# Weighted additions held back until the next correction, in a register loop of four state dimensions

**Trace summary.** The page is one execution under the profiler, slowest core; times in us unless marked ns, Lnnn a source line. Parts: engine busy times, 40 slices in busy tenths (PEclk is TensorE's granted clock), DMA queues, the critical chain, the costliest instruction groups (busy, mean ns, idle before and its releaser), DMA issues. The chain is left out here.

```text
span 3523.5 us, 32402 instructions
## 1 busy us (share of the span) xinstructions
PE 2780.9 (79%) x10134; PEld 1389.2 (39%) x10146; DVE 1917.7 (54%) x3721; ACT 1364.7 (39%) x1993; POOL 937.7 (27%) x606
## 2 busy tenths in 40 slices
PE   2048888999999899999878876683999999288317
PEld 1024444555555444444344452252333333066203
DVE  6556532222222366565554459113777777589686
ACT  1023333111111156666544420242677877343003
POOL 0014663000000000000123320303799999200005
PEclk6568999999999989999978879896999999699558
DMA  2011121000000064555300030111000000100001
GB/s 53 0 31 43 49 59 32 0 0 0 0 0 0 25 143 141 148 137 146 94 1 1 0 99 0 36 52 46 15 1 1 10 1 1 33 1 1 2 0 31
DMA packets 107458, 126.08 MB, mean 36 GB/s; under 512 B 22283, under 2 KB 60300, under 8 KB 107052
## 3 DMA queue, kind: packets, MB, share of 16 engines
q1 hardware_dynamic: 105260, 120.13, 12.8%
q0 software_dynamic: 2048, 4.20, 0.4%
HBM read 108.55 MB, written 14.16 MB: 35 GB/s over the span
## 5 line engine op out<-in xcount | busy, mean ns | idle before, releaser
L2507 PE MATMUL dots_x<-all_xt,delta_wE 128*128 128x512 f32 x768 | 366.8, 614 | 3.5 <-DVE dots_g L2602 2.0
L2492 POOL TENSOR_TENSOR dots_pr<-dots_g 128x512 f32<-128x512 f32 (+2 forms) x96 | 305.7, 3206 | 55.0 <-DVE dots_g L2602 47.3
L1046 DVE SCALAR_TENSOR_TENSOR attn_sim<-attn_sc,attn_mask 128x512 f32<-128x512 f32 (+3 forms) x256 | 125.8, 491 | 317.0 <-PE attn_sc L972 313.8
L972 PE MATMUL attn_sc<-attn_q,attn_xb 128*128 128x512 f32 (+3 forms) x768 | 295.0, 486 | 0.0
L983 PE MATMUL attn_op<-attn_sim,attn_v 128*128 128x512 f32 (+3 forms) x768 | 295.0, 486 | 0.0
L1332 DVE TENSOR_TENSOR grp_h<-grp_sq,grp_cb 128x512 f32<-128x512 f32 x256 | 176.6, 692 | 189.3 <-ACT grp_sq L1220 170.6
L1160 PE MATMUL grp_po<-grp_h,grp_down 128*128 128x512 f32 x512 | 265.1, 600 | 5.8 <-DVE grp_h L1332 5.8
L1152 PE MATMUL grp_ph<-all_xt,grp_up 128*128 128x512 f32 x512 | 263.3, 597 | 0.5 <-ACT grp_sg L1236 0.5
L2599 DVE TENSOR_TENSOR dots_m<-dots_x,dots_sg 128x512 f32<-128x512 f32 x256 | 173.7, 688 | 137.9 <-PE dots_x L2507 131.8
L1214 ACT ACTIVATE grp_r<-grp_ph 128x512 f32<-128x512 f32 x272 | 162.4, 597 | 183.4 <-PE grp_ph L1152 181.7
L2507 PEld LDWEIGHTS dots_x<-all_xt,delta_wE 128*128 128x128 f32 x768 | 136.3, 191 | 234.9 <-issue 139.7
(11 more groups left out here) (624 smaller groups left out, 4784.5 us busy)
## 6 DMA issues: line engine op xcount, KB each, us to landing
grp_cb<-grp_combine SPq DMA_DIRECT2D x512, 128.0 KB, 3.1
mix_cb<-top_weights SPq DMA_DIRECT2D x64, 256.0 KB, 3.2
cap_xs<-cap_zero SPq DMA_DIRECT2D x7, 320.0 KB, 5.6
experts_xe<-cap_xs SPq DMA_DIRECT2D x7, 320.0 KB, 3.2
all_x<-in_L_attn_x_dram SPq DMA_DIRECT2D x4, 512.0 KB, 5.2
cap_w<-in_L_ffn_W_dram SPq DMA_DIRECT2D x1, 2048.0 KB, 8.8
cap_ys<-experts_yo SPq DMA_DIRECT2D x8, 256.0 KB, 2.3
delta_h<-all_xn SPq DMA_DIRECT2D x1, 2048.0 KB
```

What stands on the lines that cost most here:

```text
L972: nc.tensor.matmul(sc[k % SC][:, 0:w], xb[:, m * P:(m + 1) * P], q[:, par, n0:n0 + w], start=True, stop=True).then_inc(s_mm, 1)
L2492: nc.gpsimd.tensor_tensor(slot[w % SLOTS][:, at:at + n], a_, b_, ALU.mult).then_inc(pool_ready, 1)
L2507: nc.tensor.matmul(bank(n, sh)[:], wE[:, 1 - k % 2, a, sh], XTj[:, k // 2, par::2], start=True, stop=True).then_inc(u_mm, 1)
```

**Starting point.**

| What | Value |
|---|---|
| Time, median of 3 | 3527.23 us |
| The profiled execution, its time and its span | 3525.25 us, span 3523.5 us |
| Busy share of PE, DVE, ACT, POOL | 79%, 54%, 39%, 27% |
| Corrections run (L680, L681, L683, L686, each on one chunk) | 28, all from 48.9 to 173.5 us, that is in batch 0 |
| Groups of four skipped whole (L761), of 128 | 112: 16 in batch 0, all 32 in each of the batches 1 to 3 |
| Groups of four entered (L759) | 16, all in batch 0 |
| Idle DVE ahead of the first addition of y (L767), 4 times | 12.8, 28.2, 20.9 and 28.9 us |
| Register work of one mask load (L750): load, address arithmetic, assertion | 0.302, 0.183, 0.023 us |
| PE busy from 48 to 174 us | 5.23 us of 126 |
| PE busy from 187 to 280, 280 to 370, 370 to 460 us | 50.04 of 93, 78.33 of 90, 75.06 of 90 us |

**Reference program.**

```python
def step(h, x_t):
    h = jnp.clip(h * A[None] + x_t[:, :, None] * Bm[None], -10.0, 10.0)
    y = jnp.einsum('bid,id->bi', h, C)
    return (h, y)
A = -jnp.clip(jnp.exp(A_log), -10.0, -0.01)
out_f = _ssm_scan(x_ssm, A, B_mat, C_mat, reverse=False)
out_b = _ssm_scan(x_ssm, A, B_mat, C_mat, reverse=True)
out = (out_f + out_b) * 0.5 * jax.nn.silu(gate)
return jnp.einsum('bli,di->bld', out, out_proj_w)
```

**Change tried.** The addition of a correction to G (`stt`) is no longer issued after its own scan. Its position and weight are kept in two registers, and it is issued when the next correction has been found, just before that one's bounds are computed; a last one follows the pass. At the first, a zero weight is added. The wait for the scan thus moves behind the bit tests and the load of the next position. Semaphores `traced` (one a dimension) and `bounded` (two) replace `fix` (three) in the pass of single chunks. In both passes the four groups of four bits become a loop of four turns over one body: the mask is shifted right in a register and its low four bits are tested. Two small memsets at the start clear the extra weight and a part of q.

```diff
-                def correct(b, k, d, many):
-                    n = k * DS + d
-                    done = (many * NSEG * DS + n) * 3
-                    if many:
-                        steps, lead = SEQ, 0
-                        sk = S_flat[:, bass.ds(k * ROW + LEAD, SEQ)]
-                        gk = G_flat[:, bass.ds(k * SEQ, SEQ)]
-                    else:
-                        steps, lead = WINDOW, LEAD
-                        at = dve.value_load(places[0:1, bass.ds(n, 1)], min_val=0, max_val=SEQ - CHUNK)
-                        sk = S_flat[:, bass.ds(k * ROW + at, WINDOW)]
-                        gk = G_flat[:, bass.ds(k * SEQ + at, CHUNK)]
+                last_at = nc.alloc_register(mybir.EngineType.DVE, "last_at")
+                last_n = nc.alloc_register(mybir.EngineType.DVE, "last_n")
+
+                def apply_last():
+                    g_at = dve.snap(last_at, min_val=0, max_val=NSEG * SEQ - CHUNK)
+                    n_at = dve.snap(last_n, min_val=0, max_val=NSEG * DS)
+                    gk = G_flat[:, bass.ds(g_at, CHUNK)]
+                    return stt(gk, q[:, LEAD:WINDOW, 1], nCBS_all[:, bass.ds(n_at, 1)], gk, ALU.mult, ALU.add)
+
+                def correct_chunk(b, n, k):
+                    at = dve.value_load(places[0:1, bass.ds(n, 1)], min_val=0, max_val=SEQ - CHUNK)
+                    dve.wait_ge(traced[b], n + 1)
+                    apply_last().then_inc(bounded[b], 1)
+                    sk = S_flat[:, bass.ds(k * ROW + at, WINDOW)]
                     L = limS[:].rearrange("p k d -> p (k d)")[:, bass.ds(n, 1)]
-                    w = nCBS[:].rearrange("p k d -> p (k d)")[:, bass.ds(n, 1)]
-                    ts(d1[:, 0:steps, 0], sk, -1.0, L, ALU.mult, ALU.add)
-                    ts(d1[:, 0:steps, 1], sk, L, None, ALU.add).then_inc(fix[b], 1)
+                    ts(d1[:, 0:WINDOW, 0], sk, -1.0, L, ALU.mult, ALU.add)
+                    ts(d1[:, 0:WINDOW, 1], sk, L, None, ALU.add).then_inc(bounded[b], 1)
+                    dve.wait_ge(bounded[b], 2 * n + 2)
+                    nc.vector.tensor_tensor_scan(q[:, 0:WINDOW].rearrange("p t a -> p (t a)"), d0[:, 0:WINDOW].rearrange("p t a -> p (t a)"),
+                                                 d1[:, 0:WINDOW].rearrange("p t a -> p (t a)"), 0.0, ALU.mult, ALU.min).then_inc(traced[b], 1)
+                    dve.reg_mov(last_at, k * SEQ + at)
+                    dve.reg_mov(last_n, n)
+
+                def correct_row(b, n, k):
+                    done = n * 3
+                    sk = S_flat[:, bass.ds(k * ROW + LEAD, SEQ)]
+                    gk = G_flat[:, bass.ds(k * SEQ, SEQ)]
+                    L = limS[:].rearrange("p k d -> p (k d)")[:, bass.ds(n, 1)]
+                    w = nCBS_all[:, bass.ds(n, 1)]
+                    ts(d1[:, :, 0], sk, -1.0, L, ALU.mult, ALU.add)
+                    ts(d1[:, :, 1], sk, L, None, ALU.add).then_inc(fix[b], 1)
                     dve.wait_ge(fix[b], done + 1)
-                    nc.vector.tensor_tensor_scan(q[:, 0:steps].rearrange("p t a -> p (t a)"), d0[:, 0:steps].rearrange("p t a -> p (t a)"),
-                                                 d1[:, 0:steps].rearrange("p t a -> p (t a)"), 0.0, ALU.mult, ALU.min).then_inc(fix[b], 1)
+                    nc.vector.tensor_tensor_scan(q[:].rearrange("p t a -> p (t a)"), d0[:].rearrange("p t a -> p (t a)"),
+                                                 d1[:].rearrange("p t a -> p (t a)"), 0.0, ALU.mult, ALU.min).then_inc(fix[b], 1)
                     dve.wait_ge(fix[b], done + 2)
-                    stt(gk, q[:, lead:steps, 1], w, gk, ALU.mult, ALU.add).then_inc(fix[b], 1)
+                    stt(gk, q[:, :, 1], w, gk, ALU.mult, ALU.add).then_inc(fix[b], 1)
...
                 def corrections(b):
-                    dve.sem_inc(apart, 1)
-                    for many in range(2):
+                    def rows(which, body, skip):
                         with dve.Fori(0, NSEG) as k:
-                            mask = dve.value_load(masks[0:1, many, bass.ds(k, 1)], min_val=0, max_val=2 ** DS - 1)
-                            for quad in range(DS // QUAD):
-                                with dve.If((mask & (((1 << QUAD) - 1) << (quad * QUAD))) > 0):
-                                    for d in range(quad * QUAD, (quad + 1) * QUAD):
-                                        with dve.If((mask & (1 << d)) > 0):
-                                            correct(b, k, d, many)
+                            mask = dve.value_load(masks[0:1, which, bass.ds(k, 1)], min_val=0, max_val=2 ** DS - 1)
+                            with dve.Fori(0, DS // QUAD) as quad:
+                                four = dve.snap((mask >> (quad * QUAD)) & ((1 << QUAD) - 1), min_val=0, max_val=(1 << QUAD) - 1)
+                                with dve.If(four > 0):
+                                    for d in range(QUAD):
+                                        with dve.If((four & (1 << d)) > 0):
+                                            body(b, k * DS + quad * QUAD + d, k)
                                         with dve.Else():
-                                            dve.sem_inc(fix[b], 3)
+                                            skip(1)
 
                                     dve.sem_inc(apart, 1)
                                 with dve.Else():
-                                    dve.sem_inc(fix[b], 3 * QUAD)
+                                    skip(QUAD)
+
+                    def skip_chunks(n):
+                        dve.sem_inc(traced[b], n)
+                        dve.sem_inc(bounded[b], 2 * n)
+
+                    dve.sem_inc(traced[b], 1)
+                    dve.reg_mov(last_at, 0)
+                    dve.reg_mov(last_n, NSEG * DS)
+                    rows(0, correct_chunk, skip_chunks)
+                    dve.wait_ge(traced[b], NSEG * DS + 1)
+                    apply_last().then_inc(bounded[b], 1)
+                    dve.wait_ge(bounded[b], 2 * NSEG * DS + 1)
+                    rows(1, correct_row, lambda n: dve.sem_inc(fix[b], 3 * n))
 
                 def gated(b):
                     dve.wait_ge(pj_used, 8 * b + 8)
-                    dve.wait_ge(fix[b], 2 * NSEG * DS * 3)
+                    dve.wait_ge(fix[b], NSEG * DS * 3)
```

More of the change, by code:

```diff
@@ L268, in mixer_and_top2 @@
         decay = s.sb("decay", [P, 1])
-        limS, nCBS = (s.sb(n, [P, NSEG, DS]) for n in ("limS", "nCBS"))
+        limS = s.sb("limS", [P, NSEG, DS])
+        nCBS_all = s.sb("nCBS", [P, NSEG * DS + 1])
+        nCBS = nCBS_all[:, 0:NSEG * DS].rearrange("p (k d) -> p k d", d=DS)
         d0 = s.sb("d0", [P, SEQ, 2])
@@ L314, in mixer_and_top2 @@
             "reach_ready", "most_ready", "out_mm", "x_added", "vector_chain", "apart"))
-        fix = [s.sem(f"fix{b}") for b in range(BATCH)]
+        fix, bounded, traced = ([s.sem(f"{n}{b}") for b in range(BATCH)] for n in ("fix", "bounded", "traced"))
         gates_in, w1_in, w2_in, stats_done, var_ready, std_ready, xn_ready = (s.sem(n) for n in (
@@ L835, in _ @@
                     c.link(nc.vector.tensor_copy(nCBS[:, dr * CT:(dr + 1) * CT], nCB[:]))
+                c.link(nc.vector.memset(nCBS_all[:, NSEG * DS:], 0.0))
+                c.link(nc.vector.memset(q[:, CT * C:WINDOW], 0.0))
                 for d in range(DS):
```

**Estimate beforehand.** The tensor engine's wait for VectorE's y was taken as the bound. Batch 0 came to 0, batches 1 to 3 to 17 us each, 51 in all, about half absorbed by slack: 3527 + 27 = 3554 us, range 3512 to 3590.

**Outcome.** The kernel now needs 0.68% more time.

The changed kernel takes 3552.08 us (median of 8 runs, 3550.27 to 3555.16), the kernel before on the same chip 3528.58 us: 23.5 us more, a ratio of 1.0068 with a 95% interval of 1.0057 to 1.0079. The profiled execution has a span of 3549.0 us.

The account below looks back on a forecast made before the run.

Parts of the forecast that it names:

- direction: Whole kernel: slower than before, chance 0.64, against faster 0.24 and within 0.2% 0.12.
- main cause: Loop over groups of four on VectorE: a turn behind every group adds 21 us in every batch.
- The price of a turn: Per group on VectorE: 0.5 us loop turn and 0.15 us register shift, 0.65 us for each of 128 groups.
- The saving of the held-back addition: Batch 0 corrections: control runs under the scan, saving 0.6 us for each of 28, 17 us.
- Batch 0 as a whole: Batch 0: 21 us of loop turns less 17 for corrections and 4 for code fetching gives 0.
- The cost of the held-back addition where there is nothing to correct: Batches 1 to 3: no correction to win time back, and no cost of the held-back addition counted.
- The slack of the tensor engine: Tensor engine, working 75 to 78 us of 90: takes about half of the 51 us in batches 1 to 3.
- a microsecond more on VectorE's stream is close to a microsecond of the kernel: Mixer, batch 0 and the next two batches: the tensor engine waits for y, 155.8 us in three waits.
- The saving in code fetching: First turn in each batch: 7 us look like code fetching; a body a quarter as long saves some 4 us.

**Why the prediction was right in direction and size, and where its steps were off.**

The prediction was 3554 us in a range of 3512 to 3590; 3552.08 was measured. Its direction and main cause were right. Four of its terms were mis-sized and one, what the held-back addition costs in batches without a correction, was put at nothing. That the total came within 2 us is luck: these errors cancel.

**Main cause: the turn of the new loop behind every group of four bits.** In the changed kernel an empty group of four takes 1.05 us of VectorE's sequencer in the first pass and 0.8 us in the second, 0.4 before, and there are 128 groups, 112 of them empty. With the loop put alone into the kernel before, it took 3561.74 us against 3529.54, 32.2 us more, and every batch was longer, by 14.9, 5.9, 6.7 and 8.3 us from its masks to its first y. Nothing else of the change adds as much: with the held-back addition on top of it the kernel is 23.5 us over the kernel before, 8.7 us less.

**The price of a turn, taken as 0.65 us for each group, was too high.** The measured segments of four empty groups rose from 2.6 to 4.9 us in the first pass and from 2.75 to 4.15 us in the second with the loop alone, which is 0.6 and 0.35 us a group. That is about 15 us a batch, and not 21. The estimate had taken 0.15 us for a register shift by the time of an address computation; in the trace after, shift and mask are two operations of about 0.05 us that start 0.08 us apart.

**The saving of the held-back addition, taken as 0.6 us for each of 28 corrections, was too small.** From the kernel with the loop alone to the changed kernel, batch 0 went from 154.8 to 131.4 us, 0.84 us a correction; with the addition held back and the loop written out, from 139.9 to 117.2 us, 0.81 us. The register move lies under the scan as well, and where the next bit is set too, scan to scan fell from 3.61 to 2.66 us. Batch 0 as a whole was forecast as even and got 8.5 us shorter.

**The cost of the held-back addition where there is nothing to correct, taken as nothing, was 13 us.** From the kernel with the loop alone to the changed kernel, the batches 1 to 3 got 2.4, 6.9 and 3.9 us longer. A skipped group of the first pass makes two semaphore increments in place of one and takes 1.05 us in place of 0.95, 1.6 us a batch; the wait for the closing addition holds the sequencer for 0.6, 1.0 and 0.6 us; and the second pass ran slower in two batches, as said at the end.

**The slack of the tensor engine, taken as half of 51 us, was hardly there.** The batches 1 to 3 lost 34.0 us, fewer than the 51 that the prices gave, and nearly all of it arrived: the next stage began 21.4 us later, where the four batches together had lost 25.5. The prediction had first said that a microsecond more on VectorE's stream is close to a microsecond of the kernel, which held, and then read PE's idle time (75 to 78 us of work in 90) as room, which did not. Part of that idle time was itself a wait for y, 17.6 us in two of the three batches, and these waits grew to 46.7 us, 29.1 us more for the 34.0 lost. Room was seen in the other direction only. With the skipped code of the second pass shortened, y came 13.9 us sooner over the four batches, and the next stage began only 4.8 us sooner.

**The saving in code fetching, taken as 4 of 7 us a batch, was right in kind and too small.** In batch 1 the first turn took 9.5 us before, 5.6 us after. Over the pace of the later turns, the first turns of the two passes together took 8.7, 7.3 and 7.6 us more in the batches 1 to 3 before, and 0.4 to 0.7 us in the changed kernel, so nearly all of it went. This accounts for the loop alone, at 15 us a batch, having made these batches only 5.9 to 8.3 us longer. Before, the time goes in stops of the sequencer behind a taken test of four bits, the longest 6.6, 4.9 and 5.5 us in the three batches; with the loop of four bodies no such stop is over 0.6 us. With the second pass's skipped body shortened and the same instructions executed, the kernel took 3522.83 us against 3529.54. The page "Runtime: NRT & Kernel Launch" of the Trainium skill, section "Instruction fetch mechanics", says that a taken branch whose target is outside the two pages held forces a fetch before execution goes on. The traces agree that skipped code costs fetches; their packets on that queue are 8 KB (16 of them, 0.13 MB), where the page speaks of blocks of 16 KiB, and for this kernel the packet in the trace counts.

**What the prediction had not seen: the two parts of the change depend on each other.** With the addition held back and 16 bodies written out, the loop over segments fetched its code anew in every turn of one batch: batch 1 took 61.5 us, 30.7 more than before, and the kernel 3540.95 us against 3529.54. Moved by 40 or 80 instructions that do nothing, the cost left batch 1 and struck batch 3, or 2 and 3 (3544.19 and 3580.24 us). The kernel before, whose bodies are shorter, has it in no batch, and neither has a loop over four bodies; whether the longer body of the held-back addition brings it on, or the place alone, is not shown. So the loop costs 32 us in the kernel before, but only 23.5 - 11.4 = 12 us in a kernel whose addition is held back, and the difference is batch 1, where the loop takes 22.5 us off. The two by themselves, 32.2 and 11.4 us (each with the shifted mask), do not add to the 23.5 measured for both.

Not settled: from which length and at which place a loop is fetched anew in every turn; the three kernels with the addition held back and the bodies written out don't tell. Nor was it tried why a segment of the second pass took 4.8 to 4.9 us in the batches 2 and 3 of the changed kernel and 4.15 us in the batches 0 and 1, with the same instructions; this makes some 6 us of its loss. The records show only where it goes: behind the two taken branches of a group, with 0.24 and 0.32 us from the branch to the next record in batch 2 and 0.19 us each in batch 1.

**What to carry to other kernels.**

Control flow on an engine's own stream is work: price each test and each loop turn from starts of sequencer records, times how often it runs when there is nothing to do, as an empty test is what runs most. Work held back until the next piece is found can hide control under an instruction of over 1 us. An idle engine that waits for the stream in question is no slack. After any edit of a loop with long bodies that are mostly skipped, look at the time of each turn and at the code packets batch by batch, since the same code can cost 3 or 11 us a turn by its place alone.

**What the runs showed of the hardware that was not expected.**

- A turn of a loop on VectorE's sequencer with nothing to do but tests took 3.3 us or 11 us with the same instructions, by its place in the code. In the slow place, code packets of 8 KB came about every 2.5 us (16 in 40 us); a pass with the same instructions had none behind its first turn.
- Forty increments of a semaphore, 4.1 us of work, took 22 us off batch 1 and put 26 us on batch 3, and eighty made the kernel 36 us slower than forty did.
- Skipped code has a price: with 64 unexecuted bodies shortened, the kernel was 6.7 us faster with no executed instruction changed. Before that, VectorE's sequencer stood still behind a single taken branch for up to 6.6 us.
